# Attention probabilities transposed as 64-row halves on two PSUM banks, in three rounds instead of five turns

**Profile.** How to read it: one execution, slowest core, us unless ns; L and a number is a source line. 1 busy time by engine, 2 the same in 40 slices (tenths; PEclk the granted TensorE clock), 3 DMA queues, 4 the chain that set the end, 5 groups by cost and what they waited for, 6 DMA issues and landing times.

```text
span 766.7 us, 21675 instructions
## 1 busy us (share of the span) xinstructions
PE 724.6 (95%) x7106; PEld 619.5 (81%) x7106; DVE 518.7 (68%) x2109; ACT 441.2 (58%) x1467; POOL 437.3 (57%) x581
## 2 busy tenths in 40 slices
PE   3999999998999998899999999999999999999996
PEld 2888888887999987678877887887887887888875
DVE  5986777653444442777598597598598598598684
ACT  3233333323334324588597587588588588588683
POOL 4585555546223330387577577577577586587572
PEclk9999999998999999999999999999999999999999
DMA  8930000003043311000001001001001001001001
GB/s 187 292 113 29 21 25 25 28 28 107 15 139 105 122 32 49 2 22 9 12 13 38 10 11 36 10 11 36 10 11 36 10 14 33 10 18 29 12 20 42
DMA packets 44589, 33.93 MB, mean 44 GB/s; under 512 B 4704, under 2 KB 39520, under 8 KB 44512
## 3 DMA queue, kind: packets, MB, share of 16 engines
q1 hardware_dynamic: 39552, 23.48, 11.0%
q0 software_dynamic: 4096, 8.40, 3.8%
q10 hardware_dynamic: 864, 1.18, 0.6%
HBM read 20.98 MB, written 12.06 MB: 43 GB/s over the span
## 4 chain that ended last, share of the span: by engine, by line
PE 43%; DVE 7%; issue 5%; POOL 3%; ACT 1%; DVEq 0%; POOLq 0%; ACTq 0%
PE bank L1294 7%; PE bank L1305 7%; PE bank L1262 6%; PE bank L180 5%; PE bank L182 4%; PE bank L181 4%; PE bank L1244 4%; PE bank L1238 3%; PE bank L1272 3%; DVE sm L1394 2%; POOL prob L1623 1%; ACT ex L1539 1%; DVE kT L1414 1%; DVE qT L1412 1%; DVE late L1431 1%
## 5 line engine op out<-in xcount | busy, mean ns | idle before, releaser
L1539 ACT ACTIVATE ex<-sm,nmx 128x160 f32<-128x160 f32 x512 | 211.5, 420 | 11.7 <-DVE nmx L1394 11.6
L1623 POOL TENSOR_TENSOR prob<-ex,rec 128x512 f32<-128x512 f32 x128 | 133.3, 1041 | 125.9 <-DVE rec L1403 122.8
L1394 DVE CUSTOM_DVE_ANT_0 sm<-bank,maskb 128x160 f32<-128x160 f32 x512 | 133.2, 321 | 39.7 <-PE bank L1244 27.5
L1557 ACT ACTIVATE pT<-bank 128x512 f32<-128x512 f32 x128 | 73.0, 591 | 97.1 <-PE bank L1294 97.1
L632 ACT ACTIVATE sil<-bank 128x512 f32<-128x512 f32 x64 | 38.3, 598 | 109.6 <-PE bank L182 107.2
L1539 ACT ACTIVATION_READ_ACCUMULATOR ex<-sm,nmx 128x1 f32 x512 | 99.0, 193 | 0.0
L348 POOL DMA_INDIRECT xg_dram<-xn_all,dest_all x64 | 65.1, 1017 | 29.9 <-issue 16.8
L1294 PE MATMUL bank<-ident,prob 128*128 128x128 f32 x512 | 74.9, 277 | 2.3 <-POOL probg L1623 2.0
L1632 POOL DMA_INDIRECT g_st<-eo_dram,gd x64 | 62.6, 978 | 21.0 <-issue 12.7
L672 PEld LDWEIGHTS bank<-wsd,acts 128*128 128x128 f32 x512 | 66.3, 191 | 10.2 <-DVE acts L527 5.6
L527 DVE TENSOR_TENSOR acts<-sil,bank 128x512 f32<-128x512 f32 x64 | 43.5, 686 | 41.2 <-PE bank L182 34.0
(11 more groups left out here) (229 smaller groups left out, 1788.6 us busy)
## 6 DMA issues: line engine op xcount, KB each, us to landing
xg_dram<-zeros SPq DMA_DIRECT2D x1, 2560.0 KB, 10.8
xgr<-xg_dram SPq DMA_DIRECT2D x8, 320.0 KB, 3.5
eo_dram<-late SPq DMA_DIRECT2D x8, 320.0 KB, 2.8
wge<-in_L_ffn_rg SPq DMA_DIRECT2D x8, 256.0 KB, 3.8
wue<-in_L_ffn_ru SPq DMA_DIRECT2D x8, 256.0 KB, 4.5
wde<-in_L_ffn_rd SPq DMA_DIRECT2D x8, 256.0 KB, 2.9
xn_all<-in_L_attn_x SPq DMA_DIRECT2D x8, 128.0 KB, 4.0
xg_dram<-xn_all,dest_all POOLq DMA_INDIRECT x64
```

What stands on the lines that cost most here:

```text
L1394: t = dve.tensor_tensor_reduce(out=sm[w % 2][:, c0 + c, :], in0=o[:, c * KEYS:(c + 1) * KEYS], in1=maskb[:, w, :], scale=-1.0, scalar=BIG, ...
L1539: t = act.activation(ex[w % 2][:, c, :], sm[w % 2][:, c, :], ACT.Exp, bias=nmx[w % 2][:, c:c + 1], scale=-1.0, accum_out=ssum[w % 2][:, c: ...
L1557: act.activation(dst, o[:], ACT.Copy).then_inc(turn_evac, 1)
L1623: t = pool.tensor_tensor(dst[:, w, :, :], ex[w % 2][:, :, k0:k1], rec[w % 2][:].unsqueeze(2).to_broadcast([P, HG, k1 - k0]), ALU.mult)
```

**Starting point.**

| what | measured |
|---|---|
| time, median of 3 runs (768.05 to 769.39) | 769.14 us |
| profiled execution: its own time, its span | 768.58 us, 766.7 us |
| busy: PE, PEld, DVE, ACT, POOL | 95%, 81%, 68%, 58%, 57% |
| transposes of prob, L1294 | 512 in the span, 277 ns each, pipelined |
| copies to pT, L1557 | 128 x 591 ns |
| granted TensorE clock from 350 to 750 us | 1.00 |
| first scores of four steps in a row begin at | 628.23, 640.83, 660.80, 672.58 us |
| ScalarE of the first of these steps, with no idle time from the first exp to the copy of turn 0 | 630.93 to 638.64 us |

**Reference program.**

```python
# x: (8, 512, 128) f32; 16 heads of 64; windows of 128 rows; 32 global keys per batch
def _L0_attn_ref(x, norm_w, w_q, w_k, w_v, w_out, scorer_w, scorer_b):
    h = x * rsqrt(mean(x * x, -1) + EPS) * norm_w
    q, k, v = (proj(w_q), proj(w_k), proj(w_v))
    ll = einsum('bhnqd,bhnkd->bhnqk', qw, kw) * scale          # in a window, causal
    _, idx = top_k(scores, G)                                  # G = 32 global keys
    lg = einsum('bhsd,bhgd->bhsg', q, kg) * scale              # masked by idx <= pos
    attn = softmax(concatenate([ll, lg], axis=-1), axis=-1)
    o = einsum('bhnqk,bhnkd->bhnqd', attn[..., :W], vw) + einsum('bhsg,bhgd->bhsd', attn[..., W:], vg)
    return x + einsum('bse,ed->bsd', o, w_out)
...
x = L0_attn_x
xn = _layernorm(x)
s = _L0_attn_ref(xn, ...)          # the stage of the change
g = _silu(_L0_ffn_ref(xn, ...))    # shared expert + 8 routed experts, top 2
return x + s * g
```

**Modification.** Each 128x128 transpose becomes two of 64 rows by 128 columns, one for either half of the rows, which write to two different banks: `xb[0]` gets the columns of query rows 0 to 63, `xb[1]` those of rows 64 to 127. The five turns become three rounds: u = 0 and 1 behind the q and k projections, u = 2 behind V, and u = 3 with the global part a step later. A round fills both banks; ScalarE copies either bank in one instruction, and the next round waits for both copies. So a step has six copies, four of 512 columns and two of 256. At g = 0 the output projection is no longer split around a turn. `pTg` becomes the last block of `pT`. A `settle` (a nop) stands ahead of each block's transposes.

```diff
-            pT = sb("pT", [P, W, HG, P])
-            pTg = sb("pTg", [P, S])
+            pT = sb("pT", [P, W + 1, HG, P])
+            pTg = pT[:, W, :, :].rearrange("p w q -> p (w q)")
...
-            TURNS = W + 1
+            RUNS = ((0, 1), (2,), (3, 4))
+            TURNS = len(RUNS)
+            run_of = {u: k for k, run in enumerate(RUNS) for u in run}
...
# TensorE, values_local
-                        pe.wait_ge(turn_evac, i * TURNS + w + 1)
+                        pe.wait_ge(turn_evac, i * (2 * TURNS) + 2 * run_of[w] + 2)
...
-                def turn(b, g, some, beside_project):
+                def turn(b, g, k, beside_project):
 
                     i = b * G + g
-                    for u in some:
-                        if u >= 2:
-                            pe.wait_ge(turn_evac, i * TURNS + u - 1)
-                        elif beside_project:
-                            pe.wait_ge(a_evac, (i + 1) * USES + u + 1)
-                        else:
-                            wait(pe, turn_evac, i * TURNS)
-                        o = xb[u % 2]
-                        for c in range(4):
-                            if u < W:
-                                if c == 0:
-                                    pe.wait_ge(prob_ready, i * W + u + 1)
-                                src = prob[:, u, c, :]
-                            else:
-                                src = probg[:, c, :, :].rearrange("p c s -> p (c s)")
-                            t = pe.transpose(o[:, c * P:(c + 1) * P], src, ident[:])
-                        t.then_inc(turn_done, 1)
+                    if k:
+                        pe.wait_ge(turn_evac, i * (2 * TURNS) + 2 * k)
+                    elif beside_project:
+                        pe.wait_ge(a_evac, (i + 1) * USES + 2)
+                    else:
+                        wait(pe, turn_evac, i * (2 * TURNS))
+                    for n, u in enumerate(RUNS[k]):
+                        if u < W:
+                            pe.wait_ge(prob_ready, i * W + u + 1)
+                        settle(pe)
+                        for c in range(HG):
+
+                            for h in range(2):
+                                rows = slice(h * HP, (h + 1) * HP)
+                                if u < W:
+                                    src = prob[rows, u, c, :]
+                                else:
+                                    src = probg[rows, c, :, :].rearrange("p c s -> p (c s)")
+                                t = pe.transpose(xb[h][:, (n * HG + c) * HP:(n * HG + c + 1) * HP], src,
+                                                 ident[rows, rows])
+                                if n == len(RUNS[k]) - 1 and c == HG - 1:
+                                    t.then_inc(turn_done[h], 1)
...
# TensorE, step
                     if before_it:
-                        turn(*before_it, (3, 4), True)
+                        turn(*before_it, 2, True)
                         values_local(*before_it)
...
-                    turn(b, g, (0,), after_it)
+                    turn(b, g, 0, after_it)
                     if last and g == G - 1:
                         last_output(range(G - 1))
                     if beside:
-                        output(b - 1, (0, 1))
-                    turn(b, g, (1,), after_it)
-                    if beside:
-                        output(b - 1, (2, 3))
+                        output(b - 1, range(W))
                     if after_it:
                         project(*after_it, (4, 5), beside)
-                    turn(b, g, (2,), after_it)
+                    turn(b, g, 1, after_it)
...
# ScalarE
-                def save_turned(b, g, some):
-                    for u in some:
-                        act.wait_ge(turn_done, (b * G + g) * TURNS + u + 1)
-                        o = xb[u % 2]
-                        dst = pT[:, u, :, :].rearrange("p c q -> p (c q)") if u < W else pTg[:]
-                        act.activation(dst, o[:], ACT.Copy).then_inc(turn_evac, 1)
+                def save_turned(b, g, k):
+                    u, n = RUNS[k][0], len(RUNS[k])
+                    for h in range(2):
+                        act.wait_ge(turn_done[h], (b * G + g) * TURNS + k + 1)
+                        act.activation(pT[:, u:u + n, :, h * HP:(h + 1) * HP].rearrange("p u c q -> p (u c) q"),
+                                       xb[h][:, 0:n * HG * HP].rearrange("p (m q) -> p m q", q=HP),
+                                       ACT.Copy).then_inc(turn_evac, 1)
...
-                    save_turned(b, g, (0, 1, 2))
+                    save_turned(b, g, 0)
+                    save_turned(b, g, 1)
```

More of the change, by code:

```diff
@@ L1150, in stage3 @@
             exp_done, rec_ready, prob_ready = (sem(n) for n in ("exp_done", "rec_ready", "prob_ready"))
-            turn_done, turn_evac, pv_done, o_evac = (sem(n) for n in ("turn_done", "turn_evac", "pv_done", "o_evac"))
+            turn_done = [sem(f"turn_done{h}") for h in range(2)]
+            turn_evac, pv_done, o_evac = (sem(n) for n in ("turn_evac", "pv_done", "o_evac"))
             out_done, out_read, mask_set = sem("out_done"), sem("out_read"), sem("mask_set")
@@ L1200, in project @@
                         if m == 0:
-                            wait(pe, turn_evac, (i - 1) * TURNS)
+                            wait(pe, turn_evac, (i - 1) * (2 * TURNS))
                         elif m in (2, 3):
@@ L1268, in values_global @@
                     i, par = b * G + g, g % 2
-                    pe.wait_ge(turn_evac, i * TURNS + TURNS)
+                    pe.wait_ge(turn_evac, (i + 1) * (2 * TURNS))
                     pe.wait_ge(vgbd_ready, i + 1)
@@ L1373, in _ @@
                     step(B - 1, g, last=True)
-                turn(B - 1, G - 1, (3, 4), False)
+                turn(B - 1, G - 1, 2, False)
                 values_local(B - 1, G - 1)
@@ L1567, in step @@
                     if before_it:
-                        save_turned(*before_it, (3, 4))
+                        save_turned(*before_it, 2)
                     exps(b, g, 0)
@@ L1593, in _ @@
                     step(B - 1, g, last=True)
-                save_turned(B - 1, G - 1, (3, 4))
+                save_turned(B - 1, G - 1, 2)
                 for f in range(2):
@@ L1620, in divide @@
                     if w == 0:
-                        wait(pool, turn_done, (b * G + g) * TURNS)
+                        for h in range(2):
+                            wait(pool, turn_done[h], (b * G + g) * TURNS)
                     for dst, (k0, k1) in ((prob, local_cols(w)), (probg, global_cols(w))):
```

**Outcome.** Run time went up by 0.57%.

The changed kernel took 773.12 us (median of 4 runs, 772.26 to 773.70) beside 768.62 us for the kernel before (median of 4 runs): ratio 1.0057, 95% interval 1.004 to 1.0074. It is slower by about 0.6%.

A forecast was written before the change was run, and what follows sets the result against it. TensorE, busy 95%, was taken to bound the attention stage, ScalarE a little behind. Per batch -0.9 + 0.7 = -0.2 us, some -2 over eight, or some +4 if pairs are held back; 770.5 us was set between, range 757 to 785.

The forecast's parts named there:

- Half transposes overlap: TensorE's transposes in each step: a pair of halves costs about half a whole one, saving about 1 us, 0.3 to 0.5 given back.
- The loop with ScalarE: Short steps g = 1 and 2: waiting for both copies makes 12.1 us against 11.8, losing about 0.3 to 0.4 us each.
- The step g = 0: The step with g = 0 of each batch: bound by TensorE, so the shorter transposes gain about 0.6 us.
- g = 3 waited for GpSimd: The step g = 3 of each batch: its round u = 2 waited for GpSimd, and it gains about 0.3 us.
- a pair held back to 80 ns: Transposes on TensorE: if loads of 128 columns slow each pair, half the saving is lost and the sum becomes some +4 us.
- The case held to be the strongest for a faster kernel: All 32 steps: halves overlap fully, ScalarE has more slack, each gains 0.5 us, 753 us; faster by over 0.2% given 0.38.

**Why the prediction was right in its cause and near in its total, and wrong in the size or sign of its terms.**

The kernel became 0.6% slower, 773.1 us against 768.6 us, because the transposes of block u = 2 now wait for both copies of the round before them. With this wait the two short steps of each batch, g = 1 and g = 2, are set by a loop of ScalarE and TensorE and no longer by TensorE's work; they went from 11.77 to 12.00 us. The wait alone, put into the kernel before, made 776.0 us of 768.8 and 12.19 us of 11.77. With u = 2 alone put back to whole transposes that wait for one copy, the changed kernel took 769.1 us. With exps of 96 instead of 160 columns in all batches but the first, which leave out a part of the softmax, the kernel before took 767.0 us and kept its 11.77 us, while the changed one took 758.9 us and 11.31 us: the TensorE time was saved, and the loop hid it.

**"Half transposes overlap, and a step saves about 1 us on TensorE, less 0.3 to 0.5."** Right in kind, too large in size. That would be 0.5 to 0.7 us; where only TensorE's work counts, the step fell by 0.46 us (11.77 to 11.31). In the last round eight halves took 0.30 to 0.34 us against 0.50 for four whole ones, a pair 0.6 of a whole one where I had assumed half. From the start of each round to what follows it, the three rounds together save about 0.7 us and not 1; about 0.2 us of it goes back at the changes of shape and the nops. The overlap had been read from score products, whose time grew with the streamed columns. The Trainium skill, "TensorE: Matmul & The Clock Gate", section "Part 3: Packing small matmuls — row/col tiling", has tiles in different row groups run concurrently. By that, the trace agrees: two halves in 0.075 us against 0.125.

**"The loop with ScalarE is 12.1 us, and g = 1 and 2 lose 0.3 to 0.4 us each."** Right in kind, a little high. The loop is 7.54 us of exps and value copies, 1.31 us of two copies until the transposes of u = 2 start, and 3.15 us from there to the next step's first exp, 12.00 us in all, and the loss is 0.24 us. I took 7.7 us for the exps and value copies from a step of the kernel before in which ScalarE stood some 0.16 us ahead of the value copies. The Trainium skill, "TensorEngine Tiling (Array Packing)", section "PSUM Bottleneck", warns that tiling makes TensorE faster but not the emptying of PSUM, which may then set the pace. This case's trace agrees: TensorE idles 0.43 us ahead of round u = 2 until the second PSUM copy is done.

**"The step g = 0 is bound by TensorE and gains about 0.6."** Wrong in size; it gained 0.21 us (19.28 to 19.07). I had counted the savings of all five blocks. Those of the last round go nowhere: before, ScalarE copied block 3 while TensorE transposed the global part, and the first exp came 1.66 us after the transposes of block 3 began (661.84 to 663.50). Now both copies, 1.07 us, come behind the whole round, and it is 1.72 us (664.95 to 666.67). What is left is the saving of the blocks 0 to 2, 1.60 us down to 1.35 us with the gap ahead of them (0.63, 0.44 and 0.53 us before; 0.87 and 0.48 after), which is about what was measured. About 0.14 us of the 0.87 is a wait that I had not counted: the first round now waits for both of VectorE's copies of q, where its first turn waited for one. Here the last k projection started at 653.23, the copies of q were done at 653.45 and the transposes started at 653.69, a gap of 0.46 us; with the short exps it is 0.32 us.

**"g = 3 waited for GpSimd and gains about 0.3."** Wrong in sign; it lost 0.15 us (13.31 to 13.46). TensorE did wait 0.31 us for GpSimd in this step before the change, but VectorE comes last there. Between its last copy of V values and its first masked scores of the next batch lies its way round the loop of the program, idle time that only "issue" ends. The timelines of VectorE, of the kernel before and then of the changed one:

```profile
639.70 1.25 DVE L1418 COPY vv<-bank 128x512 f32<-128x512 f32 x2
642.99 0.33 DVE L1394 CUSTOM_DVE_ANT_0 sm<-bank,maskb 128x160 f32<-128x160 f32 x1 [2.04 <-issue]
```

```profile
642.70 1.25 DVE L1424 COPY vv<-bank 128x512 f32<-128x512 f32 x2
646.37 0.33 DVE L1400 CUSTOM_DVE_ANT_0 sm<-bank,maskb 128x160 f32<-128x160 f32 x1 [2.41 <-issue]
```

Counted from the step's first exp (630.93 and 633.98), the V copy ended at the same place, 10.0 us; the saved TensorE time does not show on this path. What differs is the idle time, here 2.04 against 2.41 us, and on average over batches 1 to 5 2.25 against 2.48 us. Behind g = 3 of batch 6 no turn of the loop follows, and that step took 12.36 us before and 12.32 after. Why the idle time is longer after the change stays open. No run took it apart.

So the forecast of 770.5 us was 2.6 us low because its gains were too large: of 0.9 us a batch, only 0.2 came, and 0.15 went the other way, against 0.47 us lost in the two short steps where 0.7 was forecast. The sum of these terms was 2 us faster; the time became 4.5 us slower. That 770.5 us lies near is partly luck: it was set between this sum and +4 us, which stood for a pair held back to 80 ns. The measured +4.5 us lies at that end, but not by that path alone: some 0.7 of the 1 us came on TensorE, and the sum missed by more because the gains in g = 0 and g = 3 stayed out. The case held to be the strongest for a faster kernel, ScalarE with enough slack that every step gains 0.5 us, was false in slack and nearly true in the gain: 0.46 us came once ScalarE had 0.69 us less to do in each step.

**What to carry to other kernels.**

An engine that is busy 95% can have a second one just behind it: ScalarE was at 58% over the span, but in the short steps its loop through TensorE stood about 0.1 us behind, as an estimate: one more copy of some 0.5 us to wait for made the step 0.42 us longer. Before saving time on the first, add up the loop of the second: its own unbroken work, the copies that the next transposes wait for, and what follows until its next work arrives. When transposes are gathered into rounds, count how many copies stand between two rounds; a round that fills both banks gives up the overlap of one copy with the next transposes, here 0.5 us, as much as the shorter transposes save.

**What the runs showed of the hardware that I had not expected.**

In the last round of a step a pair of 64-row transposes that run side by side costs 0.075 us, 0.6 of a 128-row one (0.125 us), and not half. An exp of ScalarE that also sums was little shorter for fewer columns: exps of 160 columns follow each other every 0.41 us, exps of 96 columns every 0.36 us, so 40% fewer columns saved about an eighth of it.
